# Focal attention: one stream of heads with a lag of nine, the first softmax's sum by TensorE, and unused bf16 matmuls

### What is the reference?

```python
qkv = x @ Wqkv.T + bqkv
q, k, v = (qkv[0], qkv[1], qkv[2])          # per head 256 x 8
attn = jnp.einsum('bhqd,bhkd->bhqk', q, k) * SCALE
attn = jax.nn.softmax(attn, axis=-1)
attn = jnp.power(attn, focal_gamma[0]) * focal_alpha[0]
attn = attn / (attn.sum(axis=-1, keepdims=True) + 1e-06)
out = jnp.einsum('bhqk,bhkd->bhqd', attn, v)
out = out.transpose(0, 2, 1, 3).reshape(b, n, c)
return out @ Wproj.T + bproj
```

### What does the change do?

- All 128 heads of the eight images form one stream of steps, with no loop. In a step the first scores of head g and the second scores of head g - 9 are issued together and alternate; their rows lie in different groups of 32. The first scores have three banks.
- ScalarE no longer computes exp(s - m) of the first scores. It computes a second exponential of the second scores, with no gamma, in one instruction of 512 columns. TensorE multiplies it with a matrix that is one in column 9 only, which adds z as a tenth row of each head's output.
- The weighing is done once per block of four heads; the four heads' matmuls alternate over the four groups of 32 columns. The heads' weights are held in eight buffers of each kind.
- ScalarE, not VectorE, copies the weighed sums from PSUM. The power of z waits for the whole image's turned sums.
- In two of every four steps in which second scores are computed, TensorE does three bf16 matmuls of 512 columns whose result nobody reads.

```diff
-    LOOPS = (B - 4) // 2
+    BLOCKS = B * NBLK
+    HEADS_ALL = B * HEADS
+    LAG = 9
+    STEPS = range(-14, HEADS_ALL + 36)
...
+        spare = c.sb("foc_spare", [P, CH], BF16)
...
-        z1, zpow = c.sb("foc_z1", [P, 2, HEADS, TPB]), c.sb("foc_zpow", [P, 2, HEADS, TPB])
-        junk = c.sb("foc_junk", [P, 2, TPB, N])
-        prob = [c.sb(f"foc_prob{i}", [P, TPB, N]) for i in range(2)]
+        zpow = c.sb("foc_zpow", [P, 2, TPB, HEADS])
+        unit = c.sb("foc_unit", [P, ROWS])
+        plain = [c.sb(f"foc_plain{i}", [P, TPB, N]) for i in range(2 * HPB)]
+        prob = [c.sb(f"foc_prob{i}", [P, TPB, N]) for i in range(2 * HPB)]
         oT = [c.sb(f"foc_oT{i}", [P, N]) for i in range(2)]
-        o = c.sb("foc_o", [P, TPB, HEADS, VC])
+        o = c.sb("foc_o", [P, 2, TPB, HEADS, VC + 1])
...
-        s1_bank, s2_bank = (lambda h: c.bank[h % 2]), (lambda h: c.bank[2 + h % 2])
-        o_bank, proj_bank = (lambda blk: c.bank[4 + blk % 2]), c.bank[6]
+        s1_bank, s2_bank = (lambda g: c.bank[(0, 1, 5)[g % 3]]), (lambda g: c.bank[2 + g % 2])
+        o_bank, proj_bank = c.bank[4], c.bank[6]
...
-        def nth(it, n, per, i):
-            return it * (2 * per) + (n * per + i + 1)
-        def bodies(engine, body, tallies=()):
-            for b in range(-2, 1):
-                body(b, 0)
-            with engine.Fori(0, LOOPS) as it:
-                for b in range(1, 3):
-                    body(b, it)
-            for t in tallies:
-                t.leave_loop(LOOPS)
-            for b in range(1 + 2 * LOOPS, B + 1):
-                body(b, 0)
+        def at(step, first, every, count):
+            i = (step - first) // every
+            return range(i, i + 1) if (step - first) % every == 0 and 0 <= i < count else ()
+        projections = lambda step: at(step, -14, HEADS, B)
+        spreads = lambda step: at(step, -7, HPB, BLOCKS)
+        value_projections = lambda step: at(step, 6, HEADS, B)
+        nmax_turns = lambda step: at(step, 6, HPB, BLOCKS)
+        sums = lambda step: at(step, 15, HPB, BLOCKS)
+        o_turns = lambda step: at(step, 20, HPB, BLOCKS)
+        out_turns = lambda step: at(step, 41, HEADS, B)
+        outputs = lambda step: at(step, 45, HEADS, B)
...
+            def scores(g1, g2):
+                work = []
+                if 0 <= g1 < HEADS_ALL:
+                    if g1 % HPB == 0:
+                        pe.wait_ge(qk_ready, g1 // HPB + 1)
+                    if g1 >= 3:
+                        pe.wait_ge(max_done, g1 - 2)
+                    n, blk, r = g1 // HEADS, g1 % HEADS // HPB, (g1 % HPB) * ROWS
+                    work.append((s1_bank(g1), q1[n % 2], k1[n % 2], blk, r, s1_done))
+                if 0 <= g2 < HEADS_ALL:
+                    if g2 % HPB == 0:
+                        pe.wait_ge(q2_ready, g2 // HPB + 1)
+                    if g2 >= 2:
+                        pe.wait_ge(prob_ready, g2 - 1)
+                    n, blk, r = g2 // HEADS, g2 % HEADS // HPB, (g2 % HPB) * ROWS
+                    work.append((s2_bank(g2), k1[n % 2], q2, blk, r, s2_done))
                 for t in range(TPB):
-                    ins = pe.matmul(s1_bank(h)[:, t * N:(t + 1) * N], q1[n % 2][r:r + ROWS, blk, t * P:(t + 1) * P],
-                                    k1[n % 2][r:r + ROWS, blk, :], start=True, stop=True)
-                ins.then_inc(s1_done, 1)
-            def turn_nmax(n, it, blk):
-                pe.wait_ge(nmax_ready, nth(it, n, NBLK, blk))
+                    for bank, still, moving, blk, r, done in work:
+                        ins = pe.matmul(bank[:, t * N:(t + 1) * N], still[r:r + ROWS, blk, t * P:(t + 1) * P],
+                                        moving[r:r + ROWS, blk, :], start=True, stop=True)
+                        if t == TPB - 1:
+                            ins.then_inc(done, 1)
...
+            def weigh(m):
+                n, blk = m // NBLK, m % NBLK
+                if blk == 0:
+                    pe.wait_ge(v_ready, n + 1)
+                if m >= 1:
+                    pe.wait_ge(oT_ready, m)
+                pe.wait_ge(prob_ready, (m + 1) * HPB)
                 for t in range(TPB):
-                    ins = pe.matmul(s2_bank(h)[:, t * N:(t + 1) * N], k1[n % 2][r:r + ROWS, blk, t * P:(t + 1) * P],
-                                    q2[r:r + ROWS, blk, :], start=True, stop=True)
-                ins.then_inc(s2_done, 1)
-            def weigh(n, it, h):
-                blk, r = h // HPB, (h % HPB) * ROWS
-                if h == 0:
-                    pe.wait_ge(v_ready, nth(it, n, 1, 0))
-                if h % HPB == 0:
-                    pe.wait_ge(oT_ready, nth(it, n, NBLK, blk))
-                pe.wait_ge(prob_ready, nth(it, n, HEADS, h) + 2)
+                    for h in range(blk * HPB, (blk + 1) * HPB):
+                        r = (h % HPB) * ROWS
+                        pe.matmul(o_bank[r:r + ROWS, 0:N], v[n % 2][:, t, h, :], prob[h % (2 * HPB)][:, t, :],
+                                  start=(t == 0), stop=False)
                 for t in range(TPB):
-                    ins = pe.matmul(o_bank(blk)[r:r + ROWS, 0:N], v[n % 2][:, t, h, :], prob[h % 2][:, t, :],
-                                    start=(t == 0), stop=(t == TPB - 1))
+                    for h in range(blk * HPB, (blk + 1) * HPB):
+                        r = (h % HPB) * ROWS
+                        ins = pe.matmul(o_bank[r:r + ROWS, 0:N], unit[:, :], plain[h % (2 * HPB)][:, t, :],
+                                        start=False, stop=(t == TPB - 1))
                 ins.then_inc(av_done, 1)
-            def turn_o(n, it, blk):
-                pe.wait_ge(oT_ready, nth(it, n, NBLK, blk) + 2)
...
-            def body(b, it):
...
-            bodies(pe, body, (proj_uses, turn_uses))
+            def keep_busy(m):
+                if m >= 0:
+                    pe.wait_ge(oT_ready, m + 1)
+                for _ in range(3):
+                    pe.matmul(o_bank[:, :], spare[:, 0:P], spare[:, :], start=True, stop=True)
+            for step in STEPS:
+                if 0 <= step - LAG < HEADS_ALL and step % HPB in (2, 3):
+                    keep_busy((step - 18) // HPB)
+                scores(step, step - LAG)
+                for kind, when in ((weigh, sums), (turn_nmax, nmax_turns), (turn_o, o_turns), (turn_out, out_turns),
+                                   (output, outputs), (project, projections), (project_v, value_projections),
+                                   (spread, spreads)):
+                    for i in when(step):
+                        kind(i)
...
             act.preload_act_table(ACT.Exp)
-            def body(b, it):
-                for h in range(HEADS):
-                    if 0 <= b < B:
-                        act.wait_ge(s2_done, nth(it, b, HEADS, h))
-                        act.wait_ge(av_done, nth(it, b, HEADS, h))
-                        act.activation(prob[h % 2][:, :, :].rearrange("p t n -> p (t n)"), s2_bank(h)[:, :], ACT.Exp,
-                                       scale=gamma[:, 0:1]).then_inc(prob_ready, 1)
-                    if 0 <= b + 1 < B:
-                        par = (b + 1) % 2
-                        act.wait_ge(max_done, nth(it, b + 1, HEADS, h))
-                        act.wait_ge(e1_done, nth(it, b + 1, HEADS, h))
-                        for t in range(TPB):
-                            ins = act.activation(junk[:, h % 2, t, :], s1_bank(h)[:, t * N:(t + 1) * N], ACT.Exp,
-                                                 bias=nmax[:, par, h, t:t + 1], accum_out=z1[:, par, h, t:t + 1])
-                        ins.then_inc(e1_done, 1)
-            bodies(act, body)
+            for step in STEPS:
+                g = step - LAG
+                if 0 <= g < HEADS_ALL:
+                    act.wait_ge(s2_done, g + 1)
+                    if g % HPB == 0 and g >= 2 * HPB:
+                        act.wait_ge(av_done, g // HPB - 1)
+                    act.activation(prob[g % (2 * HPB)][:, :, :].rearrange("p t n -> p (t n)"), s2_bank(g)[:, :], ACT.Exp,
+                                   scale=gamma[:, 0:1])
+                    act.activation(plain[g % (2 * HPB)][:, :, :].rearrange("p t n -> p (t n)"), s2_bank(g)[:, :],
+                                   ACT.Exp).then_inc(prob_ready, 1)
+                for m in sums(step - 1):
+                    act.wait_ge(av_done, m + 1)
+                    if m >= 2:
+                        act.wait_ge(o_turned, m - 1)
+                    act.activation(oT[m % 2][:, :], o_bank[:, 0:N], ACT.Copy).then_inc(oT_ready, 1)
         @block.gpsimd
         def _(pool):
             for i in range(2):
                 pool.memset(v[i][:, :, :, :], 0.0).then_inc(cleared, 1)
             pool.memset(nmax_wide[:, :, :, :, :], 0.0).then_inc(cleared, 1)
+            pool.memset(spare[:, :], 0.5).then_inc(spare_made, 1)
+            pool.memset(unit[:, :], 0.0).then_inc(cleared, 1)
+            pool.wait_ge(cleared, 4)
```

(224 more changed lines are left out.)

70 lines of the change are left out of this document (16 added, 54 removed).

### What does the profiler show before the change?

One profiled execution on the slowest core, in us unless ns is written; L12 is line 12 of the kernel. 1 busy time (PEld: TensorE's weight loads), 2 busy tenths in 40 slices (PEclk: granted clock), 3 DMA queues, 4 the chain that ended last, 5 costly groups with the idle time before them and its releaser, 6 DMA issues. The chain is left out here.

```text
span 1414.2 us, 21991 instructions
## 1 busy us (share of the span) xinstructions
PE 1119.9 (79%) x6014; PEld 761.2 (54%) x6015; DVE 734.8 (52%) x2363; ACT 684.1 (48%) x1978; POOL 482.8 (34%) x622
## 2 busy tenths in 40 slices
PE   5648992699999999339983687839999999996784
PEld 2526771455555554327762555625666666664563
DVE  5682226546666653662226773255555555565622
ACT  4323441357777775114432433326666766661431
POOL 0007762111111111027750046623333333333573
PEclk9668996559999999559995869959999999996897
DMA  4401113000000000401112021120000000002113
GB/s 135 157 1 47 50 43 110 0 1 1 1 0 0 0 1 0 157 15 49 48 46 61 33 102 39 47 97 1 1 2 1 1 1 1 1 1 105 45 51 84
DMA packets 42375, 54.40 MB, mean 38 GB/s; under 512 B 7072, under 2 KB 36224, under 8 KB 41136
## 3 DMA queue, kind: packets, MB, share of 16 engines
q1 hardware_dynamic: 34096, 36.54, 7.7%
q0 software_dynamic: 8192, 16.79, 4.6%
HBM read 39.65 MB, written 13.66 MB: 38 GB/s over the span
## 5 line engine op out<-in xcount | busy, mean ns | idle before, releaser
L914 DVE TENSOR_TENSOR moe_hidden<-bank,moe_silu 128x352 f32<-128x352 f32 (+1 forms) x128 | 62.4, 487 | 251.4 <-ACT moe_silu L780 251.4
L1646 POOL TENSOR_SCALAR rel_prob<-rel_prob,rel_rz 128x256 f32<-128x256 f32 x256 | 119.2, 478 | 208.0 <-DVE rel_rz L1792 207.9
L715 PE MATMUL bank<-moe_wu,moe_xgT 128*128 x512 | 176.0, 468 | 1.0 <-DVE moe_hidden L914 0.9
L615 POOL DMA_INDIRECT moe_xg<-moe_tokens,moe_source x128 | 125.5, 981 | 150.1 <-DVE moe_source L897 112.3
L1753 ACT ACTIVATE rel_prob<-rel_prob,rel_nmax 128x256 f32<-128x256 f32 x256 | 127.1, 499 | 86.3 <-DVE rel_nmax L1785 86.3
L621 POOL DMA_INDIRECT moe_results<-moe_y,moe_target x128 | 125.7, 982 | 73.3 <-DVE moe_y L920 55.6
L1296 PE MATMUL bank<-foc_prob,foc_v 128*32 128x256 f32 x512 | 138.0, 397 | 1.7 <-ACT foc_prob L1369 1.7
L1450 DVE TENSOR_REDUCE foc_nmax<-bank 128x2 f32<-128x512 f32 x128 | 88.5, 691 | 92.7 <-PE bank L1265 88.2
L248 PE MATMUL bank<-identity,stream_n 128*128 128x128 f32 x128 | 34.5, 430 | 127.5 <-DVE stream_n L207 73.8
L1376 ACT ACTIVATE foc_junk<-bank,foc_nmax 128x256 f32<-128x256 f32 x256 | 118.3, 470 | 34.3 <-DVE foc_nmax L1450 33.8
L1785 DVE CUSTOM_DVE_ANT_0 rel_prob<-bank,rel_bias 128x256 f32<-128x256 f32 x256 | 93.3, 421 | 57.3 <-PE bank L1697 57.3
(11 more groups left out here) (304 smaller groups left out, 2295.1 us busy)
## 6 DMA issues: line engine op xcount, KB each, us to landing
moe_back<-moe_results SPq DMA_DIRECT2D x24, 256.0 KB, 4.2
moe_wu<-in_ffn_up SPq DMA_DIRECT2D x2, 2816.0 KB, 10.2
moe_wu<-in_ffn_up SPq DMA_DIRECT2D x2, 2048.0 KB, 8.3
rel_flip<-rel_table SPq DMA_DIRECT2D x1, 3072.0 KB, 10.3
moe_wd<-in_ffn_down SPq DMA_DIRECT2D x2, 1536.0 KB, 14.5
moe_tokens<-stream_n SPq DMA_DIRECT2D x8, 256.0 KB, 8.4
moe_xg<-moe_tokens,moe_source POOLq DMA_INDIRECT x128, 2.6
moe_results<-moe_y,moe_target POOLq DMA_INDIRECT x128, 2.3
```

The costliest lines, as they stand in the source:

```text
L615: pool.indirect_dma_start(xg[k % UNROLL][:, :], None, tokens.ap(), bass.IndirectOffsetOnAxis(ap=source[:, k:k + 1], axis=0)).then_inc(gath ...
L715: ins = pe.matmul(c.bank[2 * half + t % 2][:, 0:F], xgT[t % 2][:, :], w, start=True, stop=True)
L1646: ins = pool.tensor_scalar(part, part, rz[:, k % PRING, j, t:t + 1], 1.0, ALU.mult, ALU.mult)
```

### How fast was the old version?

| | before |
|---|---|
| time, median of 3 runs | 1423.74 us (1423.37 to 1426.7) |
| profiled execution | 1416.0 us, span 1414.2 us |
| TensorE matmul busy | 1119.9 us (79%) |
| VectorE busy | 734.8 us (52%) |
| ScalarE busy | 684.1 us (48%) |
| GpSimd busy | 482.8 us (34%) |
| mean granted TensorE clock | 0.87 |

### What happened to the run time?

Run time went up by 1.0%.

| | before | after |
|---|---|---|
| time, median | 1424.12 us (20 runs) | 1434.32 us (20 runs) |
| ratio after to before | | 1.010 (95% interval 1.0073 to 1.0127) |
| span of the profiled execution | 1414.2 us | 1434.6 us |
| TensorE matmul busy | 1119.9 us | 1087.3 us |
| VectorE busy | 734.8 us | 725.0 us |

The account below looks back on a forecast made before the run. TensorE's work was taken to bound the kernel: 32 us less from cheaper heads plus 12 net from shorter filling and draining gives 44 us less, 1380 us, range 1348 to 1420, with 0.85 for faster and 0.11 for slower.

Parts of the forecast that it names:

- The step that failed: Per head: VectorE hardly changes and ScalarE needs about 1.5 us, below 2.1, so both stay off the path and TensorE's work decides.
- Work per head: TensorE where the change acts: a head falls from 2.1 to about 1.85 us, some 32 us over 128 heads.
- the forecast's own terms: Four heads' weighing 2.0 to 3.2 us against 3.8; scores perhaps 0.1 us less a head; unused matmuls add some 1.3 us.
- The ends of the layer: Lag 9, not 16, removes seven filling and seven draining heads, 22 us; power of sums and longer tail return about 10.
- the named risk: TensorE's clock stays low longer or falls in four-way weighing gaps: half clock in a quarter of heads adds about 60 us.
- The unused matmuls: TensorE, six per four heads: some 1.3 us added, estimated from 256 columns in about 0.11 us.

### Why was the prediction wrong?

The prediction was 1380 us, 44 us faster; the kernel took 1434.3 us, 10 us slower than before.

**The main cause.** TensorE stands still while VectorE empties two shared PSUM banks; emptying one and freeing it for TensorE's next job is called a hand-over here. In the new schedule jobs that share a bank lie in consecutive steps six times an image, VectorE's program takes the maximum of a step before it empties what the step before left, and the weighing, which used to stand in every step and covered this, now stands in one step of four. TensorE's idle time in a stretch of 150 us rose from 3.4 to 33.1 us, 32.4 us of it waits for these hand-overs. With nothing changed but VectorE's order, hand-overs first and the maximum after them, the kernel took 1362.6 us instead of 1434.3, and 1341.8 instead of 1428.7 without the unused matmuls. A path can thus grow longer while the work of each engine on it shrinks.

**The step that failed.** The prediction said: "VectorE hardly changes. So both stay off the path, and TensorE's work decides." ("Both" are VectorE and ScalarE.) The first half is right: in the stretch in which both score streams run, from the first second scores to the last first scores, VectorE is busy for 150 us before the change and for 154 us after. The conclusion doesn't follow. VectorE, with idle time to spare, still decided when TensorE could go on, because it does its own work in program order and some of that work frees a bank. The prediction summed the durations of instructions and never asked, for each bank, how many steps lie between two uses and what VectorE does in between. Waits on the shared banks stood at nothing in its sum, and measured 32.4 us in 150. The profile of before did not have them (1.3 us in 150), but the changed program shows where they come from: four kinds of job take bank 7 in turn, in half of the blocks in three consecutive steps, VectorE's `for i in when(step - 1)` stands behind its `maximum(step)`, and the weighing of about 1 us a head that ran meanwhile is gone from three steps of four. The Trainium skill's page "PSUM — Partial Sum Buffer", section "PSUM bank collisions raise a hardware error", says that accesses of two engines to the same 32 partitions of a bank collide even at different addresses, and that the hardware doesn't arbitrate. By that the two halves of bank 7 need one hand-over; no run here shows such a collision, since every kernel waits.

**Work per head: the number came out, but not from its terms.** The forecast was 1.85 us a head. With VectorE's hand-overs first, the stretch in which both run takes 214.0 us for 119 heads, 1.80 us each; in the kernel as changed it is 282.2 us, 2.37 us each, against 246.3 us for 112 heads, 2.20 us, before. But the forecast's own terms don't add up to 1.85. Per four heads they are a weighing of 2.0 to 3.2 us instead of 3.8, scores cheaper by 0.4, and 1.3 us more for the unused matmuls: 0.3 us less at the middle of the estimate and 0.9 at its lower end, that is 2.0 or 1.9 us a head, and 10 or 29 us over the layer where the forecast has 32. The number was saved by luck, by two terms that came out cheaper than estimated. The weighing takes 0.056 us an instruction, below the estimate of 0.06 to 0.10, and a factor of 4 under the 0.24 before: 2.0 us less per four heads. The four score matmuls of a step take 0.43 us instead of 0.66, not 0.1 but 0.23 us less. The unused ones take 0.75 us for three, 1.5 instead of 1.3 us. Together that is 1.4 us per four heads. The Trainium skill's page "TensorE: Matmul & The Clock Gate", section "Measured speedup vs the span model", gives 3.07x for four row tiles and 2.38x for three column tiles; the trace here has four column tiles, of float32 and 256 columns, and a factor of about 4.

**The ends of the layer: right in size, with one omission.** I forecast 22 us less for filling and draining and 10 us given back. From the first of the first scores to the first of the second ones it is 16.7 us instead of 27.9, from the last of the first scores to the last of the second ones 15.6 instead of 25.8: 21 us. The tail from there to the end of the last residual addition grew from 7.8 to 16.5 us: 8.7 us, of which 5.4 us are the power of the sums with nothing to hide behind. This net gain of 12 us came. What I left out is that a lag of 9 also makes the stretch in which both run seven heads longer, 119 instead of 112: at 1.85 us that takes back 13 us, so the sum should have been about 1393 us. It is small beside the miss in that stretch, 282 us where 119 heads at 1.85 us are 220.

**The clock: the named risk came true in part.** The prediction feared that gaps of the four-way weighing would bring the clock down, and priced half clock in a quarter of the heads at 60 us, for 1440 us in all. That this lies near the measured 1434 us is largely luck. A quarter of the heads at half clock would take some 120 us; the clock was at half for about 68 of the 282 us (twice the missing 0.12). And it wasn't the weighing that left the gaps: the two longest falls came behind waits for hand-overs of 2.3 and 2.6 us, and with the waits filled, the weighing left as it is, there are none. One such wait is TensorE's, 2.26 us for bank 7, with nothing to do from 463.9 to 466.1 us (start:end, us, TensorE busy; clock after the last bracket):

```profile
464.00:465.00 1.00, 0.00 (x0) 0.00 (x0) 0.99 (x2) 1.00 (x3) 0.00 (x0) 1.00 0.00 0
465.00:466.00 1.00, 0.00 (x0) 0.00 (x0) 0.91 (x4) 0.63 (x2) 0.00 (x0) 0.75 0.00 0
466.00:467.00 1.00, 0.89 (x5) 0.92 (x6) 0.00 (x0) 0.00 (x0) 0.00 (x0) 0.50 0.00 0
```

The clock goes from 1.00 to 0.50, 2.4 to 1.2 GHz, inside the hole, and the work that follows runs at half. With the holes filled by 35 more unused matmuls an image, the order of everything else kept, the clock was 1.00 from 311 us on and the kernel took 1415.5 us: about 19 us is the price of the half clock, beside some 46 us of waits. The Trainium skill's page "TensorE: Matmul & The Clock Gate", section "What's actually happening", says that throttled is the default and activity releases it; the trace agrees (0.50 at the layer's start, and 1.00 for the first time at 291 us, 14 us after the second scores have joined the first).

**The unused matmuls.** I priced them at 1.3 us per four heads, 42 us over 128 heads. They take 48 us (0.75 us for each three, at full clock). Left out of the kernel as changed, they save 5.6 us, because the clock falls to 0.73 in the mean; left out where VectorE hands over first, they save 21 us, with the clock at 0.92 against 0.97. They were sized for a schedule with holes, and the holes were the better thing to remove.

What stays open is how the rest of the price of a wait divides, between the wait itself and the late start of the two other engines behind it, and whether spacing the jobs on bank 7 further apart would do as well as the new order; that wasn't tried. That the weighing once covered such waits is read from the timelines; no run put it back between the uses of a bank.

### What carries over to other kernels?

When TensorE's work is cut or gathered into fewer steps, go through each bank that several jobs share: how many steps lie between two uses, what work of TensorE covers the emptying between them, and what stands in the emptying engine's program ahead of the copy that frees it. An engine that is half idle can still set the pace through the place of one copy in its order, so put the copies that free something ahead of the work that nobody waits for. And look for the hole before keeping a clock up with unused work: a hole costs itself and the clock behind it, and filling it gets back only the second.

### What did the runs show of the hardware?

- Eight float32 matmuls of 256 columns, which the trace shows as sixteen instructions, took 0.89 us where they alternate over four groups of 32 columns, 0.056 us an instruction. The same instructions in one group after another take 0.24 us each.
- Two score matmuls of different row groups start within 0.01 us of each other (472 to 494 us of the trace), and the four of a step take 0.43 us instead of 0.66.
- Holes of TensorE and falls of the clock to half go together, but not one to one. In the changed kernel six holes of 2.3 to 2.6 us stand before the turn of the output. Within 4 us of the start of five of them the clock was at half; behind the one at 386.6 us it stayed at 1.00, up to 424 us. Holes of 1.2 us were at times followed by a fall too (1.00 at 471 us, 0.50 at 473 us), and at times not (the hole at 449 us).
- With the hand-overs first and no unused matmuls, the clock fell within 3 us of the end of four of five holes of 1.7 us (1.00 at 320 us, 0.50 at 324 us). With the unused matmuls in place the same holes were 0.9 us long, and the clock stayed at 1.00 from 286 us to the end of the first scores at 484.
